# Top-k graph blend and routed experts: the norm, the maxima, the pair table and the first expert rows in another order

## The diff under test

The norm of the shared weights leaves the threshold search of batch 0: its squares are summed between rank and mask, its total is kept behind the mask, its scale is made behind the sum with x. Of the four products that put entries aside, tiles 0 and 1 become one fused VectorE operation each, with their count by ScalarE; GpSimd keeps tiles 2 and 3. The maxima are taken ahead of the flags, and in batches 1 to 3 the flags follow hidden chunk five. The one-hot matrices of the pair table become f16, with the token in one word and the weight split over three. Two more experts are split in batches 1 and 2. The last down step is cut at chunks two and four; the first expert rows are turned at the first cut, and chunks four and five follow the first up step. The total of w2's squares is multiplied behind that up step.

```diff
-        qoh = in_room(0, INV_BUFS * P).rearrange("p (i q) -> p i q", i=INV_BUFS)
-        joh = in_room(INV_BUFS * P, INV_BUFS * 2 * ET).rearrange("p (i a j) -> p i a j", i=INV_BUFS, a=2)
+        qoh = in_room(0, INV_BUFS * P).bitcast(F16)[:, 0:INV_BUFS * P].rearrange("p (i q) -> p i q", i=INV_BUFS)
+        joh = in_room(INV_BUFS * P, INV_BUFS * 2 * ET).bitcast(F16).rearrange("p (i a j) -> p i a j", i=INV_BUFS, a=WORDS)
...
-        LAST_CUT, Z_CUT = 3, 3
+        ROWS_CUT, LAST_CUT, Z_CUT = 2, 4, 3
...
+        PUT_POOL, PUT_DVE = (2, 3), (0, 1)
...
-        POOL_JOIN, POOL_Z = {2: 1, 3: 6}, {2: 2, 3: 7}
+        POOL_JOIN, POOL_Z = {2: 2, 3: 8}, {2: 3, 3: 9}
...
-        HIGH_AT = {(1, 2): 0, (1, 4): 1, (1, 5): 2, (2, 0): 4, (2, 2): 5, (2, 4): 6, (2, 5): 7}
-        LOW_AT = {(1, 3): 0, (2, 0): 4, (2, 3): 5}
-        LAST_FIRST = 8
+        HIGH_AT = {(1, 2): 0, (1, 3): 1, (1, 4): 2, (1, 5): 3, (2, 0): 5, (2, 2): 6, (2, 3): 7, (2, 4): 8, (2, 5): 9}
+        LOW_AT = {(1, 3): 0, (1, 4): 1, (2, 0): 5, (2, 3): 6, (2, 4): 7}
+        LAST_FIRST = 10
+        LAST_AT = {0: 11, 1: 12, 2: 13, 3: 14, 5: 15}
...
             def put_entries(b):
 
-                for t in range(NT):
-                    gp.wait_ge(sm("under_end"), NT * b + t + 1)
+                for n, t in enumerate(PUT_POOL):
+                    gp.wait_ge(sm("under_end"), len(PUT_POOL) * b + n + 1)
                     gp.tensor_tensor(A[:, t, :], A[:, t, :], S[:, t, :], ALU.mult).then_inc(sm("entries_put"), 1)
...
+            def count_under(b):
+                act.wait_ge(sm("moved"), b + 1)
+                for n, t in enumerate(PUT_DVE):
+                    act.wait_ge(sm("counted"), counted(b, MOVES - 1) + n)
+                    act.activation(bank(2 + n), S[:, t, :], ACT.Sign, bias=tD[:, t:t + 1], scale=-1.0,
+                                   accum_out=cnt[:, t:t + 1]).then_inc(sm("counted"), 1)
...
             keep_sims(0)
             for i in range(MOVES):
                 count(0, i)
+            count_under(0)
             keep_ctx(1)
-            high_shared()
             keep_g(1)
             tanh(0)
+            high_shared()
             normed(0)
...
-                for t in range(NT):
-
+                for t in PUT_POOL:
                     dve.tensor_scalar(A[:, t, :], S[:, t, :], tD[:, t:t + 1], None, ALU.is_lt, ALU.add,
                                       accum_out=cnt[:, t:t + 1]).then_inc(sm("under_end"), 1)
+                for t in PUT_DVE:
+                    dve.scalar_tensor_tensor(A[:, t, :], S[:, t, :], tD[:, t:t + 1], S[:, t, :], ALU.is_lt, ALU.mult).then_inc(sm("product_put"), 1)
...
-                    link(dve.tensor_copy(pair[:, s, 0, :], tok1[:]))
-                    link(dve.tensor_copy(pair[:, s, 1, :], r16[:, W0 + s, :]))
+                    follow(dve.tensor_copy(pair[:, s, 0, :], tok1[:]))
+                rest = r16[:, 8:8 + SLOTS, :]
+                link(dve.tensor_scalar(rest, r16[:, W0:W0 + SLOTS, :], 4096.0, None, ALU.mult))
+                for part in range(1, WORDS):
+                    link(dve.tensor_copy(pair[:, :, part, :], rest))
+                    if part + 1 < WORDS:
+                        link(dve.tensor_tensor(rest, rest, pair[:, :, part, :], ALU.subtract))
...
-                dve.scalar_tensor_tensor(joh[:, c % INV_BUFS], iota_j.unsqueeze(1).broadcast_to([P, 2, ET]), r16[:, J0 + s, t:t + 1],
-                                         pair[:, s, :, t:t + 1].broadcast_to([P, 2, ET]), ALU.is_equal, ALU.mult).then_inc(sm("inv_made"), 1)
+                dve.scalar_tensor_tensor(joh[:, c % INV_BUFS], iota_j.unsqueeze(1).broadcast_to([P, WORDS, ET]), r16[:, J0 + s, t:t + 1],
+                                         pair[:, s, :, t:t + 1].broadcast_to([P, WORDS, ET]), ALU.is_equal, ALU.mult).then_inc(sm("inv_made"), 1)
...
-                if i == MOVES - 3:
-                    square_shared()
-                    sum_squares(0)
-                if i == MOVES - 2:
-                    keep_total(0)
-                if i == MOVES - 1:
-                    scale(0)
             pick(0)
-            flag_missed(0)
             for t in range(NT):
                 top(0, t)
+            flag_missed(0)
             pick_rank(0)
+            square_shared()
+            sum_squares(0)
             mask(0)
+            keep_total(0)
             add_a(0)
+            scale(0)
             join(0)
...
+                        if s == 4:
+                            for t in range(NT):
+                                top(b + 1, t)
                         if (b, s) in LOW_AT:
                             low_expert(LOW_AT[b, s])
-                        if s == 4:
+                        if s == 5:
                             flag_missed(b + 1)
-                            for t in range(NT):
-                                top(b + 1, t)
-                        if s == 5:
                             pick_rank(b + 1)
...
-                pe.matmul(bank(INV_T)[:, 0:2 * ET], qoh[:, c % INV_BUFS], joh[:, c % INV_BUFS].rearrange("p a j -> p (a j)"), start=(c == 0), stop=(c == SLOTS * TT - 1)).then_inc(sm("inv_used"), 1)
+                pe.matmul(bank(INV_T)[:, 0:WORDS * ET], qoh[:, c % INV_BUFS], joh[:, c % INV_BUFS].rearrange("p a j -> p (a j)"), start=(c == 0), stop=(c == SLOTS * TT - 1)).then_inc(sm("inv_used"), 1)
...
                         elif s == STEPS - 1 and b == B - 1:
-                            shared_down(b, s - SC, range(LAST_CUT))
+                            shared_down(b, s - SC, range(ROWS_CUT))
+                            turn_rows(0, 0)
+                            shared_down(b, s - SC, range(ROWS_CUT, LAST_CUT))
...
-                        if s == STEPS - 1:
-                            turn_rows(0, 0)
-                            total_squares(2, bank(W2_JUNK)[:, 0:1])
...
-                    if not reg and s == 1:
-                        pe.wait_ge(sm("total_kept"), 3)
+                    if not reg and s == 0:
+                        pe.wait_ge(sm("words_read"), 1)
                     up(s, par)
                 if reg or s + 1 < ET:
                     turn_rows(s + 1, 1 - par)
                 if not reg and s == 0:
+                    pe.wait_ge(sm("y_added"), NT * (B - 1) + EHT - HG0 + 1)
+                    total_squares(2, bank(EHT)[:, 0:1])
                     shared_down(B - 1, NT - 1, range(LAST_CUT, SC))
```

More of the change, by code:

```diff
@@ L214, in build @@
         tables += ET
+        WORDS = 4
+        assert TT * P <= 2048
         assert INV_BUFS * (P + 2 * ET) <= 2 * NT * N
-        qoh = in_room(0, INV_BUFS * P).rearrange("p (i q) -> p i q", i=INV_BUFS)
-        joh = in_room(INV_BUFS * P, INV_BUFS * 2 * ET).rearrange("p (i a j) -> p i a j", i=INV_BUFS, a=2)
+        qoh = in_room(0, INV_BUFS * P).bitcast(F16)[:, 0:INV_BUFS * P].rearrange("p (i q) -> p i q", i=INV_BUFS)
+        joh = in_room(INV_BUFS * P, INV_BUFS * 2 * ET).bitcast(F16).rearrange("p (i a j) -> p i a j", i=INV_BUFS, a=WORDS)
         ridx = [sb(f"ridx{i}", [P, 1], I32) for i in range(2)]
@@ L223, in build @@
         tables += 2 * SLOTS * TT
-        pair = in_room(tables, SLOTS * 2 * TT).rearrange("p (s a t) -> p s a t", s=SLOTS, a=2)
+        pair = in_room(tables, SLOTS * 2 * TT).bitcast(F16).rearrange("p (s a t) -> p s a t", s=SLOTS, a=WORDS)
         tables += SLOTS * 2 * TT
@@ L263, in build @@
         NORM_DVE, NORM_ACT = (0, 1), (2, 3)
+        PUT_POOL, PUT_DVE = (2, 3), (0, 1)
+        assert PUT_DVE + PUT_POOL == tuple(range(NT))
         def split_tiles(b):
@@ L301, in counted @@
         def counted(b, i):
-            before = sum(len(split_tiles(c)[1]) for c in range(b)) * MOVES
+            before = sum(len(split_tiles(c)[1]) * MOVES + len(PUT_DVE) for c in range(b))
             return before + (i + 1) * len(split_tiles(b)[1])
@@ L502, in _ @@
                     blend(b)
-                    if b == 0:
-                        norm(0)
                 if b == 2:
@@ L510, in _ @@
                         sigmoid(b)
+                        if b == 0:
+                            norm(0)
                         if b in POOL_JOIN:
@@ L625, in square_gate @@
             def square_gate():
-                act.activation(A[:, 0, 0:KC * E], gwT[:].rearrange("p k e -> p (k e)"), ACT.Square, accum_out=wsq[:, 1:2]).then_inc(sm("squared"), 1)
+                act.activation(hgs[:, 1, 0:KC * E], gwT[:].rearrange("p k e -> p (k e)"), ACT.Square, accum_out=wsq[:, 1:2]).then_inc(sm("squared"), 1)
             def square_expert(n):
@@ L688, in _ @@
                 if b == 2:
-                    high_expert(3)
+                    high_expert(4)
                 if b + 1 < B:
@@ L701, in _ @@
                             count(b + 1, i)
+                        if s == 3:
+                            count_under(b + 1)
                         if s == CTX_AT and b + 2 < B:
@@ L718, in _ @@
                         high_expert(HIGH_AT[b, s])
```

(57 more changed lines are left out.)

3 lines of the change are left out of this document (2 added, 1 removed).

## What the kernel has to compute

```python
sim = jnp.einsum('bhnd,bhmd->bnm', Q, K) / (jnp.sqrt(jnp.float32(d)) * H)
k = max(1, int(n * TOP_K_RATIO))                    # 153 of 512
threshold = jax.lax.top_k(sim, k)[0][:, :, -1:]
A = jax.nn.sigmoid(sim) * (sim >= threshold)
A = (A + jnp.swapaxes(A, -1, -2)) * 0.5
x = x + (1.0 - gamma) * layernorm(x) + gamma * A
z = layernorm(x).reshape(-1, H)
topk_w, topk_idx = jax.lax.top_k(softmax(z @ gate_w.T), 2)   # then normalised
y_all = einsum('eti,eih->eth', silu(z @ w1) * (z @ w3), w2)
shared = silu(z @ sw1) * (z @ sw3) @ sw2
x = x + y_selected_and_weighted + shared
```

## The kernel as it stood

| | |
|---|---|
| median of 3 runs | 581.62 us (580.97 to 584.64) |
| profiled execution | 580.86 us, span 579.1 us |
| TensorE busy (matmul) | 536.2 us (93%) |
| VectorE busy | 436.3 us (75%) |
| ScalarE busy | 303.5 us (52%) |
| GpSimd busy | 212.3 us (37%) |
| granted TensorE clock, 0 to 64 us | 0.92 of full |
| granted TensorE clock, 64 to 300 us | 1.00 of full |
| chain that ended last | TensorE 52%, VectorE 22%, ScalarE 8% |

### Its profile

One profiled execution on the slowest core, in us unless ns is written; L12 is line 12 of the kernel. 1 busy time (PEld: TensorE's weight loads), 2 busy tenths in 40 slices (PEclk: granted clock), 3 DMA queues, 4 the chain that ended last, 5 costly groups with the idle time before them and its releaser, 6 DMA issues.

```text
span 579.1 us, 10447 instructions
## 1 busy us (share of the span) xinstructions
PE 536.2 (93%) x3003; PEld 307.3 (53%) x3004; DVE 436.3 (75%) x983; ACT 303.5 (52%) x514; POOL 212.3 (37%) x320
## 2 busy tenths in 40 slices
PE   7767999999999999999899999999999999999960
PEld 4746544444444443544464666666666666666630
DVE  2687879965887779879993678788778778878850
ACT  2570377964643465244493555555555555555530
POOL 3342313214243506210013255455455455545332
PEclk9879999999999999999999999999999999999995
DMA  7993204024001400150183145445445544544422
GB/s 248 364 397 132 75 19 149 1 99 139 1 1 55 164 1 0 47 209 1 45 312 117 55 80 90 87 75 88 91 72 86 94 74 79 88 87 75 70 37 36
DMA packets 32718, 57.02 MB, mean 98 GB/s; under 512 B 3624, under 2 KB 14120, under 8 KB 32688
## 3 DMA queue, kind: packets, MB, share of 16 engines
q0 software_dynamic: 8736, 20.45, 20.5%
q1 hardware_dynamic: 22368, 35.41, 17.3%
q10 hardware_dynamic: 1584, 0.79, 0.5%
HBM read 37.77 MB, written 18.87 MB: 98 GB/s over the span
## 4 chain that ended last, share of the span: by engine, by line
PE 52%; DVE 22%; ACT 8%; issue 6%; DMA 5%; SPq 2%; POOL 1%; DVEq 0%; POOLq 0%; ACTq 0%
PE ps L1532 24%; PE ps L1550 12%; PE ps L1425 7%; ACT w_sb L634 3%; PE ps L1437 3%; DVE junk L847 3%; DVE arena L1018 2%; PE ps L1541 2%; PE ps L1449 2%; DMA out<-room,ridx 2%; DVE room L872 2%; DMA w_sb<-in_L_ffn_sw 2%; DMA arena<-in_x 2%; DVE w_sb L998 2%; SPq L337 1%
## 5 line engine op out<-in xcount | busy, mean ns | idle before, releaser
L1532 PE MATMUL ps<-w_sb,room 128*128 x936 | 146.1, 312 | 2.6 <-DVE room L1180 2.6
L1532 PEld LDWEIGHTS ps<-w_sb,room 128*128 128x128 f16 x936 | 91.1, 98 | 56.5 <-issue 3.7
L1175 DVE SCALAR_TENSOR_TENSOR sw_sb<-arena,scl,sw_sb 128x1536 f16<-128x1536 f16 x39 | 71.0, 1820 | 47.8 <-ACT sw_sb L748 47.8
L546 POOL DMA_INDIRECT out<-room,ridx x39 | 63.9, 1638 | 96.7 <-issue 78.1
L1425 PE MATMUL ps<-sw_sb,arena 128*128 128x512 f32 x192 | 91.2, 610 | 5.0 <-DVE arena L1018 5.0
L748 ACT ACTIVATE sw_sb<-arena,scl 128x1536 f16 x39 | 61.4, 1575 | 45.0 <-PE ps L1550 42.2
L1550 PE MATMUL ps<-sw_sb,room 128*128 128x512 f16 (+1 forms) x351 | 82.2, 379 | 1.3 <-DVE room L1169 1.3
L1410 PE MATMUL ps<-arena 128*128 128x512 f16 x352 | 79.9, 379 | 0.2 <-DVE arena L1018 0.2
L1425 PEld LDWEIGHTS ps<-sw_sb,arena 128*128 128x128 f32 x192 | 33.0, 189 | 53.5 <-issue 43.8
L533 POOL DMA_INDIRECT room<-z_rows,gidx x39 | 40.9, 1048 | 41.6 <-POOL gidx L527 29.0
L1410 PEld LDWEIGHTS ps<-arena 128*128 128x128 f16 x352 | 33.9, 98 | 40.6 <-DVE arena L1018 1.2
(11 more groups left out here) (214 smaller groups left out, 816.6 us busy)
## 6 DMA issues: line engine op xcount, KB each, us to landing
w_sb<-in_L_ffn_w SPq DMA_DIRECT2D x16, 704.0 KB, 7.2
arena<-in_L_ffn_w SPq DMA_DIRECT2D x7, 768.0 KB, 7.5
out<-arena SPq DMA_DIRECT2D x17, 256.0 KB, 2.1
arena<-in_x SPq DMA_DIRECT2D x16, 256.0 KB, 5.5
z_rows<-room SPq DMA_DIRECT2D x4, 1024.0 KB, 5.6
w_sb<-in_L_ffn_sw SPq DMA_DIRECT2D x2, 1280.0 KB, 9.2
sw_sb<-in_L_ffn_sw SPq DMA_DIRECT2D x1, 1280.0 KB, 11.2
room<-in_ctx ACTq DMA_DIRECT2D x3, 256.0 KB, 3.3
```

The lines of the kernel that those rows point to most:

```text
L546: gp.indirect_dma_start(out=out[:], out_offset=bass.IndirectOffsetOnAxis(ap=ridx[par][:], axis=0), in_=ysb[par], in_offset=None, compute_o ...
L1175: dve.scalar_tensor_tensor(w2hl[par][:, 1], w2_v[:, bass.ds(e, 1), :, :].rearrange("p a c n -> p (a c) n"), scl[:, 2, 0:1], w2hl[par][:, 0 ...
L1532: ins = pe.matmul(bank(EH + 2 * par + a)[:, 0:FI], zgT[par][:, hz, k, :], w13_v[:, bass.ds(e + E * a, 1), k, hw, :].rearrange("p a i -> p ...
```

## Forecast, written ahead of the run

It took VectorE's chain to bound the start, a nearly full TensorE batches 0 to 2, and VectorE the second half of the last batch's inversion. 581.6 - 4.2 - 2 + 0.7 gave about 576.0 us, range 571.5 to 581.

## Measured

New time over old: 1.0285, so slower.

The changed kernel takes 602.51 us (median of 4 runs, 595.18 to 604.68) against 581.54 us (median of 4 runs). The ratio of the fast runs alone, without the slow run of 604.68 us, is 1.0285, 95% interval 1.0237 to 1.0333, less than the 1.036 of the two medians. The prediction was 576.0 us. The profiled execution took 601.28 us.

The account below looks back on a forecast made before the run.

Parts of the forecast that it names:

- In batches 0 to 2 I give back about 2 us: TensorE nearly full there, waiting 5.0 us for hidden chunks; flags behind chunk five bring it earlier, gaining about 2 us.
- The slower case that was named: Starved TensorE 4 us, late w2 norm 2 us, batches 1 and 2 losing: 588 us; slower by over 1%, chance 0.06.
- 4.2 us was forecast: Ahead of batch 0, VectorE's chain sets the end; 4.2 us gained, nearly all from the 3.96 us Gram wait.
- One reading: Ahead of batch 0, GpSimd's four products took 4.96 us and held back the maxima.
- 0.7 us was forecast as lost: Last batch: token table about 1.7 us later, earlier turning and w2's total giving back about 1 us; net 0.7 us lost.
- The 39 expert tiles keep their pace: Expert tiles after the last batch: pace unchanged, with no term in the sum.

## Afterwards

### Why the prediction was wrong

The forecast was 576.0 us (its terms add up to 576.1) against 581.6 us before; the kernel took 602.51 us, with a ratio to the kernel before of 1.0285 (1.0237 to 1.0333).

**The main cause.** Two parts of the change multiply in batches 1 and 2: the new order in which the experts are split into high and low halves, and the new order of VectorE's queue, in which the maxima stand ahead of the low half and the flags (whether a row's rank lies outside its eight maxima) behind hidden chunk five. ScalarE got the high half of an expert ahead of the next silu, and that half waits for a low half that stands on VectorE behind the picks or the maxima; the hidden chunk on VectorE waits for the silu, and TensorE's down tile for the hidden chunk. In batch 2 ScalarE stood 5.22 and 3.49 us for low halves. TensorE then waited 4.17 us for hidden chunk four and 2.91 us for the flags, and 12 passes of its down tile ran in 10.32 us; with the order of the experts put back the same 12 took 5.81 us. Batches 1 and 2 lost 6.2 and 11.7 us. With only the order of the experts put back, the changed kernel took 587.23 us (ratio 1.0053); with only VectorE's order put back (low half, then flags, then maxima, and TensorE's sum of the flags earlier), 592.02 us (ratio 1.0129). The new order of the experts by itself, in the kernel before, cost 2.1 us (585.61 against 583.49 us, ratio 1.0030): flags and maxima stood there between the second low half and hidden chunk five, so VectorE did not wait for that chunk's silu. So the order of the experts does not make the loss alone, and neither does all the rest without it. Within VectorE's order, the place of the flags and that of the maxima were not tested apart.

**"In batches 0 to 2 I give back about 2 us": the step that failed.** It counted the waits for hidden chunks that the trace before showed, 5.0 us up to 330 us, of which 3.2 us lay in batches 0 to 2, and took the new place of the flags as a cure for them. For hidden chunk five of batch 0 it was one: the wait of 1.06 us is gone. But the step did not follow the order of each engine's queue in the tables that the diff changes: which high half waits for which low half, and what stands behind both. These batches lost 19.6 us instead. The slower case that was named (more halves and counts turn the gain into a loss) had the place, at 588 us, but neither the queue nor the clock.

**The clock was left out.** TensorE's granted clock was 1.00 over batches 1 and 2 before and fell to 0.65 of full over 18 us of batch 2: between its two levels of 1.2 and 2.4 GHz it spent most of that time at the lower. What came before was a wait of 4.17 us, eight passes, and a wait of 2.91 us. By the rows at either level (10.32 against 5.81 us for 12 passes, twice 5.40 against 3.70 us for eight) the half clock made 7.9 us of the 18 lost in batches 1 and 2; the rest is the waits themselves (12.7 us in the two batches against 2.2 us before, for hidden chunks, flags and mask). How much clock is lost behind such waits is not fixed: with the high halves one step later, the flags' wait was 2.87 us in both batches, and the 12 passes behind it took 10.41 us in one and 5.81 us in the other. The Trainium skill, "TensorE: Matmul & The Clock Gate", section "What's actually happening", says that the throttled state is the default and that activity releases it; the trace agrees, with 0.65 in the stretch of waits and 1.00 in the same stretch before.

**The start was right.** 4.2 us was forecast, nearly all of it from the wait of 3.96 us for the Gram matrix (the product of the shared weights with themselves) in the threshold search, with the small operations only moved along the same chain. The router of batch 0 starts 3.96 us earlier. The close match is partly luck: in the six traces of kernels with the new start the router starts at 61.15 to 63.53 us, in the two with the old one at 65.11 and 65.81 us. One reading was wrong without harm: GpSimd's products did not hold back the maxima in the kernel before. VectorE was busy with the flags from 38.00 us until the maxima began at 40.15 us, with no idle time between.

**Two products to VectorE: taken as free, and they are not.** The pick of tiles 0 and 1 took 0.67 us a tile, from start to start, as a count under the threshold; as a fused product it took 1.49 us, beside GpSimd's products. In batch 0, which has no expert to split, hidden chunk four came 1.6 us later behind the router for it, and the batch lost as much: 1.59 us, and 1.57 to 1.59 us in each of the changed kernel's variants. That the fused products are the cause is read from the trace; they were not taken back by themselves.

**The last batch: the pacing was right, the clock was left out here too.** 0.7 us was forecast as lost, from a token table 1.7 us later less what the moved turning of the first rows gives back; 3.1 us was lost to the first up step. A pair of one-hots took 0.48 to 0.49 us, as estimated, and the inversion's last product ended 53.0 us behind the router of batch 3 instead of 51.5 us. But the short f16 products left TensorE idle between pairs, the clock behind them was 0.76 over 10 us, and the 16 passes there took 9.91 us. With f32 products again (on top of high halves one step later) such 16 passes took 7.46 us: 2.4 us, about what the forecast lacks. That stretch fell from 65.38 to 59.85 us in the traces and the kernel from 594.13 to 589.48 us, with intervals that overlap. So the f16 table cost about 5 us, partly hidden in the changed kernel by the two low halves that left this batch.

**"The 39 expert tiles keep their pace" holds for the loop, not for its entry.** From the first to the fourth up step the changed kernel took 21.3 us instead of 19.0 us, from there to the end 249.2 us instead of 249.7 us. With w2's norm ahead of the third gather TensorE waited 1.04 us for that gather and ran the next up step in 5.43 us instead of 3.75 us. Turning this order round, on top of high halves one step later, made the stretch to the end 1.5 us shorter in the trace, though another wait of 2.37 us took the gather's place; the times do not show it (594.13 and 593.12 us, ratios 1.0169 and 1.0187).

What stays open: with the order of the experts put back, 3 us are left over the kernel before (ratio 1.0053), 6.4 us between the two profiled executions. By the traces batch 0 has 1.6 us of these, batches 1 and 2 1.1 us each (fused products and flags' place together), the last batch, with its f16 table, 3.6 us and the expert tiles 0.6 us, less 1.6 us gained at the start in that trace; these parts were not undone together.

### What to carry to other kernels

When a change moves work between places of a schedule, write down for each moved operation what it waits for and what stands behind it in its own queue; a chain that goes from one in-order queue to another and back delays whoever is last, here by 4.17 us in one batch. A wait of TensorE can cost more than its length where the clock falls after it (10.32 us for 12 passes instead of 5.81 us), so two waits close together are priced with the passes behind them at the lower level as well. Fewer passes on an engine that is paced by another may win nothing and lose the clock: the f16 table halved the inversion's passes and cost about 5 us.

### What the runs showed of the hardware that was not expected

VectorE's product of two SBUF operands beside GpSimd's products took 2.99 us for two tiles of 128 x 512, and GpSimd's own two took 2.94 us at the same time; the mask, the same VectorE operation on tiles of the same size, took 2.73 us for four. One by one, GpSimd's began at 29.87 and 31.09 us and the second ended at 32.80 us; VectorE's began at 30.37 and 31.61 us and ended at 31.69 and 33.36 us, each about 0.6 us behind a product of GpSimd, as if the two took turns. The count under a threshold, which reads one tile, kept its 0.67 us a tile beside GpSimd's products. The Trainium skill, "SBUF — State Buffer", section "Who interferes with whom", says that a VectorE instruction with two SBUF inputs contends with a GpSimd instruction that reads SBUF, and one with a single input outside the two-port modes does not. The trace agrees with both; the fused product without GpSimd beside it was not tried.
